# A two-layer graph attention kernel with one adjacency buffer, four buffers of split edge weights, two spare PSUM banks and wider spacing of the tile stages

### What is the reference?

```python
def layer(x, adj, W, a, elu):
    h = relu(layernorm(x))                       # x: (8, 2048, 256)
    Wh = h @ W                                   # W: (256, 256)
    f1, f2 = Wh @ a[:256], Wh @ a[256:]
    e = leaky_relu(f1[:, :, None] + f2[:, None, :], 0.2)
    e = where(adj > 0, e, -huge)                 # adj: (8, 2048, 2048), about 0.2% ones
    out = softmax(e, axis=-1) @ Wh
    return x + (jax.nn.elu(out) if elu else out)
```

### Which lines change?

- `adj_t` holds one graph's adjacency instead of two. A phase loads its own chunks 2 and 3 and the next phase's chunks 0 and 1, so each graph's adjacency is read once per layer.
- `g_hi` and `g_lo` have four buffers (`GS`), `g_full` stays at two (`GF`); `x_in` has eight and `hrow` three.
- Two spare banks take accumulators 0 and 1 of odd chunks. A chunk's last tile of nodes goes through the accumulators in the order 2, 3, 0, 1, and ScalarE evicts them in that order, at the start of step 1 of the next chunk instead of step 0. The chunk's end on VectorE follows a step later, while the extra shift of layer 0's last chunk goes from 2 steps to 1.
- A tile's transposes come two steps after its normalising on TensorE instead of one, its projection three instead of two, and ScalarE keeps it four steps after instead of three.
- The maximum of f2 over all nodes takes one trip to TensorE instead of two: VectorE makes a diagonal matrix, TensorE multiplies it by ones, VectorE reduces the result. `FACTOR_AT` (24) is gone; `LEVEL_AT` is 25, `EXP_AT` 26 as before.

```diff
@@ -38,7 +38,6 @@
         self.prev = self.next = None
-        self.adj_at = {}
         self.x_kept = False
@@ -54,15 +53,20 @@
     FV = F + 1
-    XS = 4
-    GS = 2
+    XS = 8
+    GF = 2
+    HS = 3
+    GS = 4
     LAG = 7
+    LAST = (2, 3, 0, 1)
+    ADJ_OWN = {0: 2, 8: 3}
+    ADJ_NEXT = {12: 0, 18: 1}
...
     REDUCE_AT = max(TILE_AT) + 4
-    FACTOR_AT = REDUCE_AT + 1
-    EXP_AT = FACTOR_AT + 2
+    LEVEL_AT = REDUCE_AT + 2
+    EXP_AT = LEVEL_AT + 1
     SPREAD_AT = EXP_AT + 1
@@ -86,16 +90,16 @@
-        adj_t = sb("adj_t", [P, 2, NC, T, CH], U8)
+        adj_t = sb("adj_t", [P, NC, T, CH], U8)
         xres = sb("xres", [P, 2, T, F])
         x_in = sb("x_in", [P, XS, F])
-        hrow = sb("hrow", [P, 2, F])
+        hrow = sb("hrow", [P, HS, F])
         hcol = sb("hcol", [P, K2, P])
...
         beta_b = sb("beta_b", [P, N])
-        g_full = sb("g_full", [P, GS, 2, CH])
+        g_full = sb("g_full", [P, GF, 2, CH])
         g_hi = sb("g_hi", [P, GS, 2, CH], F32R)
...
@@ -129,9 +133,13 @@
         acc = [pb(f"acc{t}", [P, 512]) for t in range(TC)]
+        acc_odd = [pb(f"acc_odd{t}", [P, 512]) for t in range(2)]
         ps_h = pb("ps_h", [P, K2, P + P])
...
+
+        def bank(c, t):
+            return acc_odd[t] if t < 2 and c % 2 else acc[t]
...
@@ -202,8 +208,6 @@
             a.x_kept = b.x_kept = True
-            a.adj_at = {14: (1, 1, 0), 20: (1, 1, 1)}
-            b.adj_at = {1: (1, 1, 2), 7: (1, 1, 3)}
             return [a, b]
@@ -211,8 +215,6 @@
             b.next = make(2 * r + 2, 0, 1, r)
-            a.adj_at = {20: (b.graph, b.parity, 0)}
-            b.adj_at = {0: (b.graph, b.parity, 1), 5: (b.graph, b.parity, 2), 11: (b.graph, b.parity, 3)}
             return [a, b]
@@ -323,8 +325,8 @@
         def _(pool):
-            def adj_load(graph, parity, c):
-                pool.dma_start(adj_t[:, parity, c, :, :], adj[graph, c, :, :, :]).then_inc(adj_loaded[c], 16)
+            def adj_load(graph, c):
+                pool.dma_start(adj_t[:, c, :, :], adj[graph, c, :, :, :]).then_inc(adj_loaded[c], 16)
@@ -357,17 +359,19 @@
                         tile_rstd(ph.next.p, TILE_AT[s])
-                    if s in ph.adj_at:
-                        wait(pool, g_made, COLS * ph.p + 2 * s + 2)
-                        adj_load(*ph.adj_at[s])
+                    if s in ADJ_OWN:
+                        wait(pool, g_made, COLS * ph.p + 2 * s)
+                        adj_load(ph.graph, ADJ_OWN[s])
+                    if ph.next is not None and s in ADJ_NEXT:
+                        pool.wait_ge(g_made, COLS * ph.p + 2 * s)
+                        adj_load(ph.next.graph, ADJ_NEXT[s])
...
                 if t == 0:
-                    adj_load(0, 0, 0)
+                    adj_load(0, 0)
             pool.wait_ge(beta_in_012, 16)
-            for c in range(1, NC):
-                adj_load(0, 0, c)
+            adj_load(0, 1)
             program(pool, phase)
@@ -377,15 +381,15 @@
                 if kt == 0:
-                    dve.wait_ge(adj_loaded[c], 16 * (ph.graph + 1))
+                    dve.wait_ge(adj_loaded[c], 16 * (ph.p + 1))
                     dve.wait_ge(beta_in_012 if c < NC - 1 else beta_in_3, 16 * (ph.p + 1))
...
-                    wait(dve, g_lo_made, STEPS * ph.p + NQ * c + m - GS + 1)
+                    wait(dve, g_lo_made, STEPS * ph.p + NQ * c + m - GF + 1)
                 nc.vector.scalar_tensor_tensor(
-                    out=g_full[:, m % GS, i, :], in0=beta_b[:, CH * c:CH * c + CH],
-                    scalar=r_col[:, ph.odd, kt:kt + 1], in1=adj_t[:, ph.parity, c, kt, :], op0=ALU.max, op1=ALU.mult).then_inc(g_made, 1)
+                    out=g_full[:, m % GF, i, :], in0=beta_b[:, CH * c:CH * c + CH],
+                    scalar=r_col[:, ph.odd, kt:kt + 1], in1=adj_t[:, c, kt, :], op0=ALU.max, op1=ALU.mult).then_inc(g_made, 1)
@@ -398,7 +402,7 @@
                 wait(dve, pair_done, k - GS + 1)
-                nc.vector.tensor_tensor(g_lo[:, s % GS, :, :], g_full[:, s % GS, :, :],
+                nc.vector.tensor_tensor(g_lo[:, s % GS, :, :], g_full[:, s % GF, :, :],
                                         g_hi[:, s % GS, :, :].bitcast(F32), ALU.subtract).then_inc(g_lo_made, 1)
@@ -424,14 +428,12 @@
                 nc.vector.tensor_reduce(out=fmax[:], in_=wh[:, :, F + 1], axis=AX, op=ALU.max).then_inc(reduced, 1)
-
-            def top(n):
-                dve.wait_ge(fmax_turned, n + 1)
-                nc.vector.tensor_reduce(out=fmax_top[:], in_=ps_w[0:1, 0:P], axis=AX, op=ALU.max).then_inc(top_made, 1)
+                dve.wait_ge(reduced, 3 * n + 2)
+                nc.vector.tensor_scalar(diag[:], ident_f[:], fmax[:], None, ALU.mult).then_inc(reduced, 1)
             def arguments(n):
-                dve.wait_ge(top_spread, n + 1)
-                nc.vector.tensor_copy(fmax_all[:], ps_w[:, P:P + 1]).then_inc(fmax_made, 1)
+                dve.wait_ge(fmax_spread, n + 1)
+                nc.vector.tensor_reduce(out=fmax_all[:], in_=ps_w[:, 0:P], axis=AX, op=ALU.max).then_inc(fmax_made, 1)
                 dve.wait_ge(fmax_made, n + 1)
@@ -448,11 +450,11 @@
-                return 2 if ph.layer == 0 and c == NC - 1 else 0
+                return 1 if ph.layer == 0 and c == NC - 1 else 0
...
-                if q == 2 + end_shift(ph, c):
+                if q == 3 + end_shift(ph, c):
                     dve.wait_ge(fix_steps, 3 * (NC * ph.p + c) + 1)
@@ -461,38 +463,38 @@
                 q -= end_shift(ph, c)
-                if q == 1:
+                if q == 2:
                     dve.wait_ge(acc_kept, 4 * k + 4)
...
                                             ALU.is_equal).then_inc(fix_steps, 1)
-                if q == 2:
+                if q == 3:
                     nc.vector.copy_predicated(
...
                         wh_mean[:, ph.odd, :].unsqueeze(1).broadcast_to([P, TC, FV])).then_inc(fix_steps, 1)
-                if q == 3:
+                if q == 4:
                     dve.wait_ge(fix_steps, 3 * k + 2)
                     nc.vector.reciprocal(rden[:], acc_sb[:, :, F]).then_inc(fix_steps, 1)
-                if q in (4, 5) and ph.layer == 0:
-                    if q == 4:
+                if q in (5, 6) and ph.layer == 0:
+                    if q == 5:
                         dve.wait_ge(fix_steps, 3 * k + 3)
                         wait(dve, res_loaded[c], 16 * ph.graph)
-                    for t in (2 * q - 8, 2 * q - 7):
+                    for t in (2 * q - 10, 2 * q - 9):
                         row = xres[:, ph.parity, TC * c + t, :]
...
                                                        in1=row, op0=ALU.mult, op1=ALU.add).then_inc(x1_made, 1)
-                if q in (5, 7) and ph.layer == 1:
-
-                    lot = (q - 5, q - 4)
+                if q in (6, 7) and ph.layer == 1:
+
+                    lot = (2 * q - 12, 2 * q - 11)
                     j = 16 * ph.graph + 4 * c
...
                         dve.wait_ge(elu_parts, j + t + 1)
-                        e = expy[:, t % 2, :]
+                        e = expy[:, t, :]
                         nc.vector.scalar_tensor_tensor(out=e, in0=e, scalar=1.0, in1=acc_sb[:, t, 0:F],
...
                         row = xres[:, ph.parity, TC * c + t, :]
-                        nc.vector.scalar_tensor_tensor(out=row, in0=expy[:, t % 2, :], scalar=-1.0, in1=row,
+                        nc.vector.scalar_tensor_tensor(out=row, in0=expy[:, t, :], scalar=-1.0, in1=row,
                                                        op0=ALU.add, op1=ALU.add).then_inc(out_made, 1)
@@ -521,9 +523,7 @@
                             reduce(ph.next.p)
-                        if s == FACTOR_AT:
-                            top(ph.next.p)
-                        if s == FACTOR_AT + 1:
+                        if s == LEVEL_AT:
                             arguments(ph.next.p)
...
@@ -586,9 +585,9 @@
                 act.wait_ge(rstd_steps, 4 * j + 4)
-                wait(act, h_turned, j - 1)
+                wait(act, h_turned, j - HS + 1 if t else j)
                 src = x_in[:, t % XS, :] if ph.layer == 0 and not ph.x_kept else xres[:, ph.parity, t, :]
-                nc.scalar.activation(hrow[:, t % 2, :], src, ACT.Relu, bias=shift[:, q:q + 1],
+                nc.scalar.activation(hrow[:, t % HS, :], src, ACT.Relu, bias=shift[:, q:q + 1],
                                      scale=rstd[:, q:q + 1]).then_inc(h_made, 1)
@@ -596,7 +595,7 @@
                 if t == 0:
-                    wait(act, reduced, 2 * ph.p)
+                    wait(act, reduced, 3 * ph.p)
                 for k in range(K2):
...
@@ -645,7 +644,7 @@
                 wait(act, pair_done, k - GS + 1)
-                nc.scalar.activation(g_hi[:, s % GS, :, :], g_full[:, s % GS, :, :], ACT.Copy).then_inc(g_hi_made, 1)
+                nc.scalar.activation(g_hi[:, s % GS, :, :], g_full[:, s % GF, :, :], ACT.Copy).then_inc(g_hi_made, 1)
@@ -659,21 +658,19 @@
```

(76 more changed lines are left out.)

### What does the profiler show before the change?

One profiled execution on the slowest core, in us unless ns is written; L12 is line 12 of the kernel. 1 busy time (PEld: TensorE's weight loads), 2 busy tenths in 40 slices (PEclk: granted clock), 3 DMA queues, 4 the chain that ended last, 5 costly groups with the idle time before them and its releaser, 6 DMA issues.

```text
span 1917.9 us, 43987 instructions
## 1 busy us (share of the span) xinstructions
PE 1821.2 (95%) x13952; PEld 1752.5 (91%) x13952; DVE 1737.0 (91%) x2915; ACT 1250.3 (65%) x2993; POOL 636.6 (33%) x1018
## 2 busy tenths in 40 slices
PE   4899999999999999999999999999999999999997
PEld 3899999989999899999989999999999989999897
DVE  5989899898898989989899998999989899898997
ACT  4757667685666856667566675676757676576754
POOL 1523415153151522406234061451614425153000
PEclk9999999999999999999999999999999999999999
DMA  6642211272112721136111470114601245000101
GB/s 151 69 45 45 23 34 32 37 131 36 39 38 39 131 25 44 37 56 113 21 46 35 65 116 10 49 38 70 112 1 52 45 83 89 18 7 12 45 23 34
DMA packets 58413, 100.61 MB, mean 52 GB/s; under 512 B 3904, under 2 KB 49728, under 8 KB 54080
## 3 DMA queue, kind: packets, MB, share of 16 engines
q0 software_dynamic: 4608, 33.56, 17.8%
q1 hardware_dynamic: 53568, 64.11, 10.6%
HBM read 181.40 MB, written 16.91 MB: 103 GB/s over the span
## 4 chain that ended last, share of the span: by engine, by line
PE 74%; DVE 14%; issue 7%; ACT 2%; DVEq 1%; DMA 1%; POOL 0%; SPq 0%; ACTq 0%; POOLq 0%
PE acc L784 20%; PE acc L786 19%; PE acc L785 19%; PE ps_w L746 11%; DVE g_lo L401 6%; DVE g_full L386 5%; PE ps_h L734 3%; ACT g_hi L648 1%; PE acc L746 1%; DVE expy L490 1%; DVE stat L415 1%; DMA g_full<-in_L_gnn_a 1%; ACT wh L637 0%; PE ps_h L767 0%; DVE xres L495 0%
## 5 line engine op out<-in xcount | busy, mean ns | idle before, releaser
L784 PE MATMUL acc<-v_hi,g_hi 128*128 128x258 f32 x4096 | 1209.0, 295 | 64.3 <-DVE g_lo L401 51.0
L786 PE MATMUL acc<-v_hi,g_lo 128*128 128x258 f32 x4096 | 1163.0, 284 | 0.0
L785 PE MATMUL acc<-v_lo,g_hi 128*128 128x258 f32 x4096 | 1160.6, 283 | 0.0
L648 ACT ACTIVATE g_hi<-g_full 128x1024 fp32r<-128x1024 f32 x512 | 541.9, 1059 | 585.8 <-PE acc L786 542.1
L784 PEld LDWEIGHTS acc<-v_hi,g_hi 128*128 128x128 f32 x4096 | 778.5, 190 | 89.1 <-DVE g_lo L401 41.2
L785 PEld LDWEIGHTS acc<-v_lo,g_hi 128*128 128x128 f32 x4096 | 780.2, 190 | 2.2
L786 PEld LDWEIGHTS acc<-v_hi,g_lo 128*128 128x128 f32 x4096 | 777.9, 190 | 0.0
L386 DVE SCALAR_TENSOR_TENSOR g_full<-beta_b,r_col,adj_t 128x512 f32<-128x512 f32 x1024 | 739.7, 744 | 31.6 <-issue 10.1
L401 DVE TENSOR_TENSOR g_lo<-g_full,g_hi 128x1024 fp32r<-128x1024 f32 x512 | 625.7, 1222 | 102.0 <-ACT g_hi L648 95.5
L344 POOL TENSOR_TENSOR vareps<-moment,eps 128x1 f32<-128x1 f32 (+1 forms) x244 | 119.9, 491 | 796.4 <-DVE moment L421 794.7
L746 PE MATMUL ps_w<-wcat,hcol 128*128 128x258 f32 x960 | 248.3, 381 | 0.0
(11 more groups left out here) (60 smaller groups left out, 1084.3 us busy)
## 6 DMA issues: line engine op xcount, KB each, us to landing
adj_t<-in_adj POOLq DMA_DIRECT2D x32, 1024.0 KB, 13.8
xres<-in_x SPq DMA_DIRECT2D x32, 512.0 KB, 11.4
out_x<-xres SPq DMA_DIRECT2D x32, 512.0 KB, 6.0
beta_b<-beta_rows SPq DMA_DIRECT2D x16, 768.0 KB, 4.3
x_in<-in_x SPq DMA_DIRECT2D x96, 128.0 KB, 2.1
beta_b<-beta_rows SPq DMA_DIRECT2D x16, 256.0 KB, 3.4
wcat<-in_L_gnn_W SPq DMA_DIRECT2D x2, 256.0 KB, 7.0
g_full<-in_L_gnn_a SPq DMA_DIRECT2D x2, 256.0 KB, 8.7
```

The source lines that it names most:

```text
L648: nc.scalar.activation(g_hi[:, s % GS, :, :], g_full[:, s % GS, :, :], ACT.Copy).then_inc(g_hi_made, 1)
L784: nc.tensor.matmul(acc[t][:, 0:FW], hi, v_hi[:, kt, :], start=(kt == 0), stop=False)
L785: nc.tensor.matmul(acc[t][:, 0:FW], hi, v_lo[:, kt, :], start=False, stop=False)
L786: ins = nc.tensor.matmul(acc[t][:, 0:FW], lo, v_hi[:, kt, :], start=False, stop=(kt == T - 1))
```

### How fast was the old version?

| what | value |
|---|---|
| median of 3 runs | 1922.67 us (1921.08 to 1929.96) |
| the profiled execution's own time | 1919.59 us |
| its span | 1917.9 us |
| TensorE busy | 1821.2 us, 95% |
| VectorE busy | 1737.0 us, 91% |
| ScalarE busy | 1250.3 us, 65% |
| GpSimd busy | 636.6 us, 33% |
| DMA queue of the adjacency | 33.56 MB written, 17.8% of 16 engines' span |
| mean granted TensorE clock | 0.99 of 2.4 GHz |

### What was predicted before the run?

The prediction took TensorE to bound a phase's middle and VectorE its end. It summed 1922.7 - 15 (waits removed) + 40 (late evictions at steps 8 and 16) = 1948 us, 8 times in 10 between 1890 and 1980.

### Did it help?

New time over old: 1.0384, so slower.

| kernel | median | range |
|---|---|---|
| before | 1921.88 us | 1918.42 to 1929.96 |
| changed | 1998.29 us | 1994.19 to 1999.06 |

The ratio of the changed kernel to the one before is 1.0384, with a 95% interval of 1.0355 to 1.0414: slower, by 76 us.

A forecast was written before the change was run, and what follows sets the result against it.

The forecast's parts named there:

- The loading of the adjacency: Adjacency's second loading, through a phase: each chunk has eight steps or more and should hide; no cost in the sum.
- The evictions behind the tile's copies: Steps 8 and 16: TensorE waits some 1.35 us for ScalarE's late eviction, twice in each of 15 phases, 40 us added.
- The wider spacing of the tile stages: Step 23: VectorE's reduction waits for the last tile, projected in 22, losing its lead; gain held to 15 us.
- The gain: Phase end: fewer waits for g_lo (51.0 us) and evictions (10.2 us); 15 of the 61 us granted.
- The strongest way to the other side: Lead survives into next phase, nearly all 61 us of waits go, stalls at 8 and 16 hide: about 1865 us; faster 0.29.

### Why the time came out at 1998 us and not at the forecast 1948

The changed kernel took 1998.3 us against 1921.9. The forecast was 1948 us with a range of 1890 to 1980: the direction was right, the size too small. The main cause is the meeting of two loads, forecast at nothing: 40 us, measured with the other two costs in place; without it the kernel took 1958.2 us. Late evictions and wider spacing cost 36 and 40 us when either is undone alone, but 65 and not 76 when both are, and a gain of 27 us stands against them.

**The loading of the adjacency, forecast at nothing: 40 us, and the step that failed.** The prediction said that each chunk has eight steps or more and should hide. That holds for the chunk itself; what was left out is what else is in flight. At step 0 of a phase GpSimd issues chunk 2, and SyncE, released at the same moment by the last g_full of the phase before, issues the first eight tiles of x_in in the six phases whose successor takes its rows from there. VectorE needs the first of them in that very step. The kernel before had kept the two apart: in such a phase its only load of adjacency stood at step 20, behind the last tile. The DMA of that stretch in the changed kernel (q0 is GpSimd's queue with the chunk, q1 SyncE's with the tiles; packets, MB, share of 16 engines; then the two issues):

```profile
q0 software_dynamic: 144, 1.05, 66.6%
q1 hardware_dynamic: 1232, 1.26, 23.7%
...
adj_t<-in_adj POOLq DMA_DIRECT2D x1, 1024.0 KB, 14.3
x_in<-in_x SPq DMA_DIRECT2D x8, 128.0 KB, 13.2
```

The tiles land when the chunk does, 13 to 14 us after issue instead of 2.1, although each is an eighth of its size. VectorE stood still 57.0 us in six waits, and TensorE ran dry behind it and came back at 1.2 GHz. With only the load of chunk 2 moved from step 0 to step 4 the waits were gone and the kernel took 1958.2 us, inside the forecast range. In the kernel before, the single buffer and its schedule alone gave 2033.8 us; with chunk 2 at step 4 and eight x_in buffers the same single buffer gave 1924.7 us against 1920.3. So the cost is the meeting of two loads and not the traffic.

How a tile comes to wait for the whole chunk can be read from the packets. From 776 to 785 us the profile has 112 packets of the chunk's queue and 113 of the tiles', one for one although a packet of a tile is an eighth as long; from 785 to 789 us, with the chunk all but done, it has 1034 of the tiles'. The chunk has 144 packets, 9 for each of 16 engines, and a tile of 128 rows of 1 KB has 8 for each if they are spread evenly, so taking turns stretches the first tile over nearly the whole chunk. The Trainium skill says in "DMA: Bandwidth & Descriptors", section "Queues, rings and completion order", that a DMA engine goes round its queues one packet at a time. The trace agrees, with 112 packets to 113.

**The evictions behind the tile's copies, forecast at 40 us: 36 measured.** The prediction said that TensorE, at the first two chunk boundaries of a phase, has 1.35 us to wait for an eviction that stands behind a tile's copies and normalising in ScalarE's list. The order was read rightly. ScalarE around the first boundary of a phase, in the changed kernel (start, us, instruction):

```profile
821.34 0.27 ACT L600 ACTIVATE hcol<-ps_h 128x128 f32<-128x128 f32 x1
821.49 0.20 ACT L600 ACTIVATION_READ_ACCUMULATOR hcol<-ps_h 128x1 f32 x1
821.59 0.28 ACT L600 ACTIVATE hcol<-ps_h 128x128 f32<-128x128 f32 x1
821.74 0.21 ACT L600 ACTIVATION_READ_ACCUMULATOR hcol<-ps_h 128x1 f32 x1
821.84 0.61 ACT L590 ACTIVATE hrow<-x_in,shift,rstd 128x256 f32<-128x256 f32 x1
822.33 1.22 ACT L666 ACTIVATE acc_sb<-acc 128x258 f32<-128x258 f32 x4
```

and TensorE, which has only the matmuls of the two spare banks to do meanwhile:

```profile
821.69 0.28 PE L779 MATMUL acc_odd<-v_hi,g_lo 128*128 128x258 f32 x1
822.77 0.39 PE L777 MATMUL acc<-v_hi,g_hi 128*128 128x258 f32 x1 [0.80 <-ACT acc_sb L666]
```

The wait was 0.80 us here, not the 1.35 forecast for each, and all of them together 25.9 us in 39 waits: the copies overlap one another, 0.99 us from the start of the first column copy to the start of the eviction, where the forecast added their durations to 1.55. With the eviction put back into step 0 behind the high part, beside the load at step 4, the kernel took 1922.6 us, 36 below the load moved alone. That is more than TensorE's direct waits, and VectorE's waits for g_hi fell by 27 us with it, so the late eviction seems to have cost elsewhere too; how much is not told apart. A direct wait forecast too long and a cost that was not in the sum gave a total near 40: the agreement is partly luck. With the old spacing in place the early eviction was worth only 25 us, 1917.9 to 1893.3.

**The wider spacing of the tile stages, forecast only as a smaller gain: 40 us.** This is the second step that failed, in its size. The prediction said that the last tile, projected in step 22 and kept in 23, holds up VectorE's reduction and throws its lead away just ahead of the stretch that VectorE bounds. The trace shows this wait, 41.3 us against 1.4 before, and with the old spacing, beside the load at step 4, it was 10.7 us and the kernel took 1917.9 us. But the prediction priced it only by cutting the gain to 15 us; in that sum a lost lead could at worst bring the time back to where it was. In the kernel before this stop took 1.4 us in all, so the spacing brings a loss of its own. With the load moved and the evictions early, only the gain and the wide spacing are left of the sum's terms: that kernel took 1922.6 us against 1920.3, 2 us lost where the prediction had 15 won. With the evictions early the old spacing was worth 29 us, 1922.6 to 1893.3. How the 40 us divide between this wait and the rest of what the spacing moves stays open.

**The gain, granted at 15 us net of that loss: 27 us by itself.** With the late load, the late eviction and the wide spacing all undone, what is left of the change (four buffers of g_hi and g_lo, spare banks and the shorter path of the maximum in the main) gave 1893.3 us against 1920.3. The parts were not separated from one another. The strongest way to the other side, a lead that lasts and some 61 us of waits gone, did not come about even then: 41 us of waits for g_lo remained, 33.4 and 7.7. One new stop was in no forecast and no run undid it: the change has ScalarE make its half of the elu one step ahead of VectorE's half instead of two, and VectorE waited 42.7 us for it in 37 times, 54.2 us with all three undone, against 2.4 us before. What it costs is open.

**The sum.** From 1920.3 us: 27 off for what is left with all three undone, 65 on for late evictions and wide spacing together (1893.3 to 1958.2; 36 + 40 less some 11 that both share), 40 on for the collision gives 1998 us. These are the measured steps from one kernel to the next, so that they add up proves nothing; another order of undoing would divide them otherwise. Against the prediction's own terms, 15 us won became 2 lost, 40 for the evictions became 36, and nothing for the adjacency became 40. The time left the range by the last of these: the sum had no term for a load that meets another.

### What carries over to other kernels?

When a transfer is moved, list what else is issued at the same instant and who waits for it first: room for the transfer itself says nothing about a small urgent load that shares the engines with it. When a producer's stage is moved a step later, follow the last item to the consumer in whose list it stands in front of everything else; here four buffers instead of two did not make up for such a stop. When ready accumulators are evicted late, look at what stands ahead of the eviction in the evicting engine's list, and whether that work itself waits for the stalled engine.

### What did the runs show of the hardware?

- 128 KB loads issued beside a 1 MB converting load (its bytes are read from HBM as int32 and written as uint8) landed in 13.2 us in the median of eight, the first of them in 14.2, the 1 MB load in 14.3. In the kernel before, where no chunk was in flight, the median was 2.1 us; with the chunk issued four steps later the first tile of that phase took 2.9 us with seven others behind it.
- After TensorE had run dry at about 780 us for 10.4 us, the granted clock of the next windows was 0.50; it issued 19 matmuls in 4 us there, against 33 at full clock in the kernel before.
- ScalarE's instructions overlap in the profile: two copies, their read-outs and a normalise of 1.57 us by their durations took 0.99 us from the first start to the next instruction's start.
- Doubling the adjacency's traffic from 33.56 to 67.11 MB, 17.8% to 34.9% of the DMA engines' time, left VectorE's mean time for g_full at 744 ns and the kernel's time where it was (ratio 1.0011, 0.9992 to 1.0031).
